# Token loads first, and one set of products for key and query routing logits, in the opening of an attention and routing kernel

**Profile.** One profiled execution on the slowest core, in us unless ns is written; L12 is line 12 of the kernel. 1 busy time (PEld: TensorE's weight loads), 2 busy tenths in 40 slices (PEclk: granted clock), 3 DMA queues, 4 the chain that ended last, 5 costly groups with the idle time before them and its releaser, 6 DMA issues.

```text
span 776.9 us, 17339 instructions
## 1 busy us (share of the span) xinstructions
PE 731.4 (94%) x6062; PEld 562.4 (72%) x6068; DVE 477.9 (62%) x1076; ACT 420.9 (54%) x1527; POOL 225.2 (29%) x309
## 2 busy tenths in 40 slices
PE   4999999999999899999999999789999999999996
PEld 3778788878886566666666667668778787787875
DVE  5433333369886787777777764575665656656563
ACT  3344444432224567667776774475665756657462
POOL 3130000000003797776677741021312211001011
PEclk9999999999999999999999998999999999999997
DMA  8601000000001323333333330000000000000001
GB/s 250 285 1 56 0 0 0 0 0 0 2 0 43 91 60 81 88 83 86 84 83 85 85 86 1 1 12 8 17 4 14 10 8 2 0 0 0 0 1 55
DMA packets 26063, 32.69 MB, mean 42 GB/s; under 512 B 7056, under 2 KB 15760, under 8 KB 25360
## 3 DMA queue, kind: packets, MB, share of 16 engines
q1 hardware_dynamic: 24720, 29.25, 13.6%
q0 software_dynamic: 1280, 2.62, 1.3%
HBM read 12.98 MB, written 2.10 MB: 19 GB/s over the span
## 4 chain that ended last, share of the span: by engine, by line
PE 57%; DVE 10%; issue 9%; POOL 8%; ACT 6%; POOLq 6%; DVEq 2%; DMA 1%; SPq 1%; ACTq 0%
PE ps L735 9%; PE ps L747 9%; PE ps L999 7%; PE ps L1059 6%; POOLq L570 4%; PE ps L1026 4%; PE ps L722 4%; PE ps L1042 4%; PE ps L716 4%; ACT stage L1282 3%; POOL early L562 3%; DVE stage L1622 2%; PE ps L1035 2%; POOL early L581 2%; POOLq L572 2%
## 5 line engine op out<-in xcount | busy, mean ns | idle before, releaser
L562 POOL TENSOR_TENSOR early<-stage 128x512 f32<-128x512 f32 x64 | 89.0, 1412 | 55.6 <-DVE stage L1622 38.5
L1282 ACT ACTIVATE stage<-ps,nmB 128x128 f32<-128x128 f32 x256 | 90.2, 381 | 22.3 <-DVE nmB L1655 21.8
L1338 ACT ACTIVATE early<-ps,nmC 128x128 f32<-128x128 f32 (+1 forms) x224 | 77.7, 363 | 43.4 <-DVE dnC L1718 43.3
L747 PE MATMUL ps<-stage 128*128 128x128 f32 (+2 forms) x448 | 86.1, 321 | 1.4 <-DVE stage L1520 1.2
L735 PE MATMUL ps<-stage,early 128*128 128x128 f32 (+2 forms) x448 | 86.4, 321 | 0.0
L735 PEld LDWEIGHTS ps<-stage,early 128*128 128x128 f32 x448 | 65.2, 191 | 24.5 <-issue 15.5
L747 PEld LDWEIGHTS ps<-stage 128*128 128x128 f32 x448 | 65.5, 191 | 12.1 <-issue 1.9
L1026 PEld LDWEIGHTS ps<-stage,early 128*128 128x128 f32 x448 | 55.5, 191 | 25.5 <-issue 25.5
L1227 ACT ACTIVATE stage<-ps 128x512 f32<-128x512 f32 x64 | 31.4, 491 | 65.2 <-PE ps L735 65.2
L1042 PE MATMUL ps<-early,stage 128*128 128x512 f32 (+1 forms) x112 | 59.2, 610 | 4.3 <-ACT early L1350 4.3
L1026 PE MATMUL ps<-stage,early 128*128 128x128 f32 (+1 forms) x448 | 60.0, 280 | 3.3 <-DVE early L1691 2.5
(11 more groups left out here) (196 smaller groups left out, 1495.1 us busy)
## 6 DMA issues: line engine op xcount, KB each, us to landing
early<-early SPq DMA_DIRECT2D x256, 64.0 KB, 2.0
x<-in_x SPq DMA_DIRECT2D x4, 256.0 KB, 4.4
stage<-in_cq SPq DMA_DIRECT2D x1, 1024.0 KB, 7.2
stage<-in_ck SPq DMA_DIRECT2D x1, 1024.0 KB, 9.1
stage<-in_cv SPq DMA_DIRECT2D x1, 1024.0 KB, 11.1
stage<-in_co SPq DMA_DIRECT2D x1, 1024.0 KB, 13.1
early<-in_wqk SPq DMA_DIRECT2D x1, 1024.0 KB, 14.3
xrows<-xhat SPq DMA_DIRECT2D x1, 1024.0 KB, 5.2
```

Of the source, the lines that this page charges most:

```text
L562: pool.tensor_tensor(to, a, b, (ALU.subtract, ALU.add)[f]).then_inc(rot_in, 1)
L747: t = pe.matmul(ps[:, b, q0:q1], vN[:, b % 2, m, :], simA[:, b % 2, s, at:at + q1 - q0], start=False, stop=False, skip_group_check=True)
L1282: t = act.activation(pB[:, u % 2, at, :], ps[:, 4 + h, i * P:(i + 1) * P], ACT.Exp, bias=nmB[:, u % 2, at:at + 1], accum_out=rsB[:, u % 2, ...
L1338: act.activation(pC[:, k, hg, 0:n], ps[:, 5 + k, hg * P:hg * P + n], ACT.Exp, bias=nmC[:, k, hg:hg + 1], accum_out=rsC[:, k, hg:hg + 1])
```

**Old kernel.**

| | us |
|---|---|
| median of 3 executions | 778.88 (778.61 to 780.72) |
| the profiled execution, its own time | 778.74 |
| its span in the profile | 776.9 |
| TensorE busy | 731.4 (94%) |
| VectorE busy | 477.9 (62%) |
| ScalarE busy | 420.9 (54%) |
| GpSimd busy | 225.2 (29%) |

**Computes.**

```python
def layer0(x, Wq, Wk, Wv):                      # x (4, 512, 128)
    Q, K, V = (jnp.einsum('bnd,hed->bhne', x, w) for w in (Wq, Wk, Wv))
    scores = jnp.einsum('bhne,bhme->bhnm', Q, K)
    sim = jnp.where(causal, jax.nn.relu(scores), 0.0) / n
    return x + jnp.einsum('bhnm,bhmv->bnv', sim, V)

def router(x, routing_tokens, mask, num_tokens):
    s = jnp.einsum('bnd,gd->bgn', x, routing_tokens)      # the routing logits
    scores = coor_descent(s, k, mask[:, None, :])         # 20 iterations
    sel_scores, sel_idx = jax.lax.top_k(scores, num_tokens)
    ...
ctx = jnp.broadcast_to(x[:, None, :-W, :], (b, nwins, nctx, d)).reshape(b * nwins, nctx, d)
xw = x.reshape(b, n // W, W, d)[:, 1:].reshape(b * nwins, W, d)
q_idx, q_scores, queries, q_sel_mask = router(xw, rt_q, qmask, 32)
_, kv_scores, key_values, kv_sel_mask = router(ctx, rt_kv, ctx_mask, 128)
```

**Modification.** The four token loads are issued first, ahead of the query and key weights of the first layer. The routing tokens of the queries get 8 columns (group, batch) in the same weight tile as those of the keys, at columns 64 to 71, and the four products run over all 512 tokens; the 56 query products are gone. VectorE copies the 8 query rows to a tile RU, and SyncE spreads them with seven small transfers (8 rows of 64 values each) to the 56 query rows of RS. TensorE's first head waits for VectorE to have read the logits (logits_in); the maximum over RS and the start of the router (r_start) come later, in VectorE's program behind the first unit of stage A. The value weights are turned behind the logits rather than ahead of the tokens. GpSimd writes 12 columns of weight tiles rather than 24.

```diff
--- before.py
+++ after.py
@@ -34,6 +34,7 @@
 KV_SETS = WQ - KV_W0
 KV_ROWS = KV_SETS * B * G
 Q_ROWS = WQ * B * G
+RT_ROWS = 64 + G * B
 Q_AT = 64
 NEG = -1.0e30
 TAKEN = -3.0e38
@@ -205,8 +206,7 @@
         bv, o = part(stage, o, [PAIRS, D])
         aq, o = part(stage, o, [HA, D])
         ak, o = part(stage, o, [HA, D])
-        RTk, o = part(stage, o, [B, KV_ROWS])
-        RTq, o = part(stage, o, [WQ * B, Q_ROWS])
+        RT, o = part(stage, o, [B, RT_ROWS])
         o = 5120
         before_routed = o
         nkb, o = part(stage, o, [G, PAIRS, H])
@@ -313,6 +313,8 @@
         w_in = sem("w_in")
         nulls_out = sem("nulls_out")
         logits = sem("logits")
+        logits_in = sem("logits_in")
+        s_spread = sem("s_spread")
         r_start = sem("r_start")
         r_u = sem("r_u")
         r_l = sem("r_l")
@@ -420,7 +422,7 @@
         block = ctx.enter_context(nc.Block())
 
 
-        J_GA, J_WV, J_XNT, J_XLNT, J_END = 0, 2, 4, 8, 12
+        J_GA, J_XNT, J_WV, J_XLNT, J_END = 0, 2, 6, 8, 12
 
         STEP_HEADS = NITER // UNITS
         NU = B * PAIRS
@@ -441,11 +443,9 @@
                 sp.dma_start(aq[:, heads, :], dram["Wq"][heads].rearrange("h e d -> e h d")).then_inc(s_wa[half8], 16)
                 sp.dma_start(ak[:, heads, :], dram["Wk"][heads].rearrange("h e d -> e h d")).then_inc(s_wa[half8], 16)
 
-            load_x(0)
-            load_x(1)
+            for b in range(B):
+                load_x(b)
             load_scores(0)
-            load_x(2)
-            load_x(3)
             load_scores(1)
             sp.dma_start(ident[:], dram["ident"]).then_inc(s_ident, 16)
             sp.dma_start(rtq[:], dram["rt_q"]).then_inc(s_rtw, 16)
@@ -467,6 +467,10 @@
             for t, name, landed in ((cq, "cq", s_wc), (ck, "ck", s_wc), (cv, "cv", s_wo), (co, "co", s_wo)):
                 sp.dma_start(t, dram[name]).then_inc(landed, 16)
             sp.dma_start(wqk_in.rearrange("p a k h f d -> p a (k h f d)"), dram["wqk"]).then_inc(s_wqk, 16)
+            sp.wait_ge(logits_in, 1)
+            for w in range(WQ):
+                sp.dma_start(RS[Q_AT + G * B * w:Q_AT + G * B * (w + 1), 0:W],
+                             RU[Q_AT:Q_AT + G * B, W * w:W * (w + 1)]).then_inc(s_spread, 16)
             sp.wait_ge(s_xhat, B)
             sp.dma_start(xrows.rearrange("(c p) d -> p c d", p=P), xhat[:]).then_inc(s_rows, 16)
 
@@ -495,26 +499,23 @@
         def _(pool):
             pool.memset(nkb, 0.0).then_inc(s_cleared, 1)
             pool.memset(nvb, 0.0).then_inc(s_cleared, 1)
-            pool.memset(RTk, 0.0).then_inc(s_cleared, 1)
-            pool.memset(RTq, 0.0).then_inc(s_cleared, 1)
+            pool.memset(RT, 0.0).then_inc(s_cleared, 1)
             pool.memset(zerob[:], 0.0)
             pool.wait_ge(s_ident, 16)
             pool.tensor_copy(identb[:], ident[:])
             pool.drain().then_inc(s_zero, 1)
-            pool.wait_ge(s_cleared, 4)
+            pool.wait_ge(s_cleared, 3)
             pool.wait_ge(s_rtw, 32)
-            flat = RTk.rearrange("p b r -> p (b r)")
+            flat = RT.rearrange("p b r -> p (b r)")
+
+            def diagonal(at, column):
+                return pool.tensor_copy(flat[:, at:at + (B - 1) * (RT_ROWS + 1) + 1:RT_ROWS + 1],
+                                        column.broadcast_to([P, B]))
             for w in range(KV_W0, WQ):
                 for g in range(G):
-                    at = kv_row(w, g, 0)
-                    pool.tensor_copy(flat[:, at:at + (B - 1) * (KV_ROWS + 1) + 1:KV_ROWS + 1],
-                                     rtk[:, g:g + 1].broadcast_to([P, B]))
-            flat = RTq.rearrange("p c r -> p (c r)")
-            for w in range(WQ):
-                for g in range(G):
-                    at = w * B * Q_ROWS + q_row(w, g, 0)
-                    last = pool.tensor_copy(flat[:, at:at + (B - 1) * (Q_ROWS + 1) + 1:Q_ROWS + 1],
-                                            rtq[:, g:g + 1].broadcast_to([P, B]))
+                    diagonal(kv_row(w, g, 0), rtk[:, g:g + 1])
+            for g in range(G):
+                last = diagonal(Q_AT + g * B, rtq[:, g:g + 1])
             last.then_inc(s_rt, 1)
 
             pool.wait_ge(prep_in, J_GA + 2)
@@ -666,13 +667,7 @@
                     t = pe.matmul(to[:, k * D:(k + 1) * D], aq[:, 4 * j + k, :], ak[:, 4 * j + k, :],
                                   start=True, stop=True)
                 t.then_inc(prep_out, 1)
-            pe.wait_ge(s_wb, 16)
             pe.wait_ge(s_ident, 16)
-            for j in range(2):
-                to = job(J_WV + j)
-                for k in range(4):
-                    t = pe.transpose(to[:, k * P:(k + 1) * P], bv[:, 4 * j + k, :], ident[:])
-                t.then_inc(prep_out, 1)
             for b in range(B):
                 to = job(J_XNT + b)
                 pe.wait_ge(s_xn, b + 1)
@@ -682,21 +677,20 @@
             pe.wait_ge(prep_in, J_XNT + B)
             pe.wait_ge(s_rt, 1)
             for b in range(B):
-                t = pe.matmul(ps[0:KV_ROWS, 1, 0:CTX], RTk[:, b, :], xnT[:, b, 0:CTX],
-                              start=(b == 0), stop=(b == B - 1))
+                t = pe.matmul(ps[0:RT_ROWS, 1, :], RT[:, b, :], xnT[:, b, :], start=(b == 0), stop=(b == B - 1))
             t.then_inc(logits, 1)
+            pe.wait_ge(s_wb, 16)
+            for j in range(2):
+                to = job(J_WV + j)
+                for k in range(4):
+                    t = pe.transpose(to[:, k * P:(k + 1) * P], bv[:, 4 * j + k, :], ident[:])
+                t.then_inc(prep_out, 1)
             for b in range(B):
                 to = job(J_XLNT + b)
                 pe.wait_ge(s_xh2, b + 1)
                 for k in range(BLK):
                     t = pe.transpose(to[:, k * P:(k + 1) * P], xh2[:, b * BLK + k, :], ident[:])
                 t.then_inc(prep_out, 1)
-            for w in range(WQ):
-                for b in range(B):
-                    t = pe.matmul(ps[Q_AT:Q_AT + Q_ROWS, 2, 0:W], RTq[:, w * B + b, :],
-                                  xnT[:, b, W * (w + 1):W * (w + 2)],
-                                  start=(w == 0 and b == 0), stop=(w == WQ - 1 and b == B - 1))
-            t.then_inc(logits, 1)
             pe.wait_ge(g_loaded, 1)
             pe.wait_ge(prep_in, J_END)
             pe.wait_ge(s_wv, 16)
@@ -824,7 +818,7 @@
                     if more and (jobs or first):
                         a_v(nh, nb)
                     if first and b == 1:
-                        pe.wait_ge(r_start, 1)
+                        pe.wait_ge(logits_in, 1)
                     if first and b > 0:
                         clear_sums(b)
                     a_sums(h, b, 0)
@@ -1194,13 +1188,13 @@
                 return to[:, at:at + 7:2, :]
 
             evacuate(J_GA, 2, GA)
-            evacuate(J_WV, 2, wv)
             for b in range(B):
                 act.activation(xnT[:, b, :], job(J_XNT + b), ACT.Copy).then_inc(prep_in, 1)
             act.wait_ge(s_var, 2)
             act.activation(tmp3[:, 1:3, :], var3[:, 1:3, :], ACT.Ln)
             act.drain()
             act.activation(rs3[:, 1:3, :], tmp3[:, 1:3, :], ACT.Exp, scale=-0.5).then_inc(s_ln, 1)
+            evacuate(J_WV, 2, wv)
             act.wait_ge(s_const, 16 * N_CONST)
             for b in range(B):
                 act.activation(xlnT[:, b, :], job(J_XLNT + b), ACT.Identity, bias=lnb[:, 0:1],
@@ -1479,17 +1473,13 @@
             dve.wait_ge(s_const, 16 * N_CONST)
             dve.memset(RS[:], 0.0)
             dve.drain()
-            qrows = slice(Q_AT, Q_AT + Q_ROWS)
+            qrows, qeach = slice(Q_AT, Q_AT + Q_ROWS), slice(Q_AT, Q_AT + G * B)
             dve.tensor_copy(RS[qrows, W:], rmask[qrows, W:])
-            dve.wait_ge(logits, 2)
+            dve.wait_ge(logits, 1)
+            dve.tensor_copy(RU[qeach, :], ps[qeach, 1, W:N])
             dve.tensor_tensor(RS[0:KV_ROWS, :], ps[0:KV_ROWS, 1, 0:CTX], rmask[0:KV_ROWS, :], ALU.add)
-            dve.tensor_copy(RS[qrows, 0:W], ps[qrows, 2, 0:W])
-            dve.drain()
-            dve.tensor_reduce(rsmax[:], RS[:], AX.X, ALU.max)
             dve.memset(rm[:], 0.0)
-            dve.drain()
-            dve.nop().then_inc(r_start, 1)
-
+            dve.drain().then_inc(logits_in, 1)
 
             def new_bound(i):
 
@@ -1594,6 +1584,10 @@
                             t = dve.tensor_scalar(xhat[:, k, :], xn[:, k, :], rs3[:, 2, k:k + 1], 2.0**20,
                                                   ALU.mult, ALU.mult)
                         t.then_inc(s_xhat, 1)
+                        if b == 0:
+                            dve.wait_ge(s_spread, 16 * WQ)
+                            dve.tensor_reduce(rsmax[:], RS[:], AX.X, ALU.max)
+                            dve.drain().then_inc(r_start, 1)
                     if steps and not (first and b == 0):
                         descend(4 * h + b)
                     if late is not None:
```

**After the run.** New time over old: 0.9971, so close to no change.

| | kernel before | changed kernel |
|---|---|---|
| median, us (lowest to highest) | 778.61 (774.96 to 781.36) | 776.01 (773.84 to 779.02) |
| executions | 21 | 21 |
| ratio of the times, 95% interval | | 0.9971 (0.9957 to 0.9985) |
| the profiled execution, its own time, us | 778.74 | 774.83 |
| its span, us | 776.9 | 773.0 |

The changed kernel is faster by 0.29%, with an interval of 0.15% to 0.43%: 1.2 to 3.3 us.

The account below looks back on a forecast made before the run. TensorE was taken as busy almost without a break from stage A, which starts about 2.0 us earlier; after ScalarE's wait for the router 1.4 us are kept. 778.9 - 1.4 = 777.5 us, range 775.9 to 779.2.

Parts of the forecast that it names:

- The start of stage A: End of the opening on TensorE: first product at about 27.4 us before the change, forecast about 2.0 us earlier.
- the cost of turning the value weights: Opening, behind the key products: about 1.7 us, forecast to eat most of the lead of VectorE's earlier chain.
- ScalarE's last evacuation: End of the opening on ScalarE: forecast to end at 25.3 us still, as before the change.
- The token statistics: Opening, VectorE: with all tokens loaded first, their 2.51 us wait should shrink to about 0.4 us.
- the chain of VectorE: Opening, VectorE's work with all tokens loaded first: forecast to run 2.1 us earlier.
- The small transfers and the wait for them: Behind the large weights: spread rows at 35.5 us, router at 36.3 us, ScalarE waits 0.6 us, TensorE keeps 1.4 us.
- The sum: Whole kernel: 778.9 us less the 1.4 us that TensorE keeps, 777.5 us.
- The other side: Small transfers land 4 us later than put, ScalarE then TensorE stand still, 781.5 us; a slower result got chance 0.07.

**Why the prediction was right in its sum and wrong in its terms.**

The main cause of the measured gain is an earlier opening. Stage A is the part of the kernel that starts when the opening ends, and the product of its third batch is the first one that was late because of the seven small transfers. Over the traces of the two kernels, stage A starts at 24.90 us on average in the changed kernel and at 27.86 us in the kernel before: 3.0 us earlier. A new wait gives 1.3 us of that back (the distance from the start to the product of the third batch grows from 12.75 us to 14.05, 13.20 and 14.95 us), so that 1.6 us are kept (third batch at 38.97 us on average, 40.61 before). Measured were 778.61 us before and 776.01 us after, ratio 0.9971 with an interval of 1.2 to 3.3 us, and in a second comparison 0.9965 with 1.4 to 4.0 us. The 1.6 us lie within both.

The total follows the opening in its sign in every variant that was timed. With the token loads first and the value weights turned later, but the products not merged, the third batch came at 38.50 us and the ratio was 0.9970; with the merged products alone at 39.02 us and 0.9978 (0.9956 to 1.0); with the whole change and the small transfers issued ahead of the last large load at 38.14 us and 0.9954; the kernel before against itself gave 0.9992 (0.9974 to 1.001). With the products for the logits done twice in the changed kernel, stage A started at 28.23 us, the third batch came at 40.99 us, and the kernel took 779.89 us where the kernel before took 777.51 (ratio 1.0020, 1.0002 to 1.0038). The mean granted clock was 0.990 against 0.993 in that comparison, so it shows the sign and not the size.

- **The start of stage A, forecast 2.0 us earlier: mis-sized.** In the first pair of traces it was 2.5 us, on average 3.0. The step that failed is the cost of turning the value weights at their new place, put at 1.7 us. That was their duration at the old place (1.65 us); behind the logits the same eight transposes took 1.04 us. ScalarE's last evacuation therefore ended at 24.76 us, not at the forecast 25.3. Why they took less there is shown below the list. A smaller part of the difference is the reading of the start in the kernel before: 27.4 us in the forecast, 27.56 in the trace.
- **One late execution of the kernel before is in the average.** In it TensorE waited 1.69 us for the load of the value weights, its transposes of the tokens took a median of 417 ns where another trace has 273, and stage A started at 28.80 us. Without it stage A starts 2.6 us earlier and 1.3 us are kept. In the new order the transposes of the tokens no longer stand behind that load, which the forecast did not count as a gain.
- **The parts.** Against the first trace of the kernel before, the reorderings alone (tokens loaded first, value weights turned later) brought the product of the third batch forward by 1.8 us, the merged products alone by 1.3 us. Together they can give more than either: with the small transfers ahead of the last large load it was 2.2 us, in a trace whose tokens came 0.3 us late. In the change as it stands the wait takes that back, and the ratio of the reorderings alone, 0.9970, is that of the whole change, 0.9971: no measured time shows a gain from merging the products.
- **The token statistics: near.** Their wait was forecast to shrink from 2.51 to 0.4 us, and became 0.87 us; the chain of VectorE runs 1.8 us earlier, where 2.1 were forecast.
- **The small transfers and the wait for them: the mechanism was right, its size a single number where there is a range.** The forecast had the router start at 36.3 us and ScalarE wait 0.6 us. In three traces of the changed kernel ScalarE's first exponential came at 36.70, 35.44 and 37.51 us, after waits of 1.33, 0.48 and 2.23 us. The cause was shown by issuing the seven transfers ahead of the last large load: the maximum over the rows came at 33.55 us, right behind VectorE's own work, and every wait was gone. With the router's maximum as late as 36.83 us, the opening kept only 0.4 us.
- **The sum: near, by two errors that cancel, which is luck.** 1.4 us were forecast; the openings give 1.6 on average, from terms of 3.0 and 1.3 us where 2.0 and 0.6 stood. The measured gain is 2.6 us by the medians and 2.3 us by the ratio, and the 776.01 us lie 0.1 us inside the range, which ended at 775.9. What lies between 1.6 and 2.6 us is not attributed. The interval allows it to be scatter: the changed kernel's three openings alone span 2.1 us, and the kernel before's four span 1.3.
- **The other side (781.5 us, transfers landing 4 us later than put at 35.5 us) didn't come.** The latest maximum was at 36.83 us. But the risk was of the right kind: each microsecond by which the transfers came later was a microsecond off the gain.

The value weights took 1.65 us at the old place though nothing was waited for there: each transpose took longer. Here are the transposes in the kernel before and in the changed one, and then, in the kernel before, four products of the same shape at its end, where the granted clock is 0.50 (durations in ns, lowest, median and highest, then the starts in us):

```profile
L674 PE MATMUL ps<-ident,stage x8: 273/421/421, 12.6 to 13.9; 128*128 128x128 f32 x8
```

```profile
L686 PE MATMUL ps<-ident,stage x8: 272/272/273, 20.4 to 21.1; 128*128 128x128 f32 x8
```

```profile
L1149 PE MATMUL ps<-stage x4: 421/421/422, 768.6 to 769.7; 128*128 128x128 f32 x4
```

Ahead of 13.8 us TensorE was thus at the pace of its lower clock level, and at the new place at that of the higher one. The profile's figure of the granted clock is 1.00 in both stretches; in the first 14 us the durations contradict it. The 1.7 us of the forecast were the price at the lower level.

Two things that look like the change in the two profiles are not. The spans of the first pair differ by 3.9 us, of which 1.2 are the opening. About 1.6 us are a longer stretch at half clock at 480 us in the kernel before (mean granted clock 0.66 over 480 to 490 us, against 0.83), and 1.1 us are its last 16 products, at 0.64 us in each row of two products where full clock has 0.39. The kernel before, profiled again, had 0.83 at 480 us, and in two of its four traces the last products ran at full clock. The changed kernel, profiled again, had 0.69 over 480 to 490 us and was at 0.50 once more from 497 to 503 us. So the first loss is met in both kernels and is of the execution. The second was met in two of the four traces of the kernel before and in that of the merged products alone, but in none of the three of the changed kernel: it isn't there each time, and whether it is rarer in the changed kernel stays open.

Of the small transfers, the trace of the changed kernel shows that the queue's traffic is nearly over when their landing is still awaited (us, then busy times of the engines, granted clock, DMA share, GB/s):

```profile
32.00:33.00 1.00, 1.00 (x13) 0.88 (x13) 1.00 (x4) 0.00 (x0) 0.00 (x0) 1.00 0.54 198
33.00:34.00 1.00, 1.00 (x17) 0.88 (x14) 0.32 (x2) 0.17 (x1) 0.00 (x0) 1.00 0.05 5
34.00:35.00 1.00, 1.00 (x5) 0.68 (x5) 0.00 (x0) 1.00 (x3) 0.00 (x0) 1.00 0.00 0
```

The maximum that waits for the small transfers starts at 36.02 us. The trace's records of DMA packets say where the time goes. The seven transfers are 56 packets of 256 bytes. In the three traces of the changed kernel the last of them ends at 33.7, 32.8 and 35.2 us, and the maximum starts 2.3, 1.9 and 1.6 us behind it. With the seven transfers issued ahead of the last load the last packet ends at 31.1 us. So the scatter of the wait is for the most part that of the moment at which the packets get their turn. The Trainium skill, page "DMA: Bandwidth & Descriptors", section "Queues, rings and completion order", says that on each DMA engine the descriptors of a ring are taken in order. By that rule small transfers issued behind the large loads get their turn on a DMA engine only behind the loads' share of it; the trace with the small transfers put ahead of the last load agrees, with the maximum at 33.55 instead of 36.02 us. The same page, section "Anatomy of one DMA — SWDGE (gpsimd) path", puts the fixed cost of a transfer at about 2 us, most of it for the confirmation that the last byte has arrived. It says this of transfers issued by GpSimd; here SyncE issues them, and the traces show nearly the same, the 1.6 to 2.3 us from the end of the last small packet to the start of the maximum.

**What to carry to other kernels.**

Before work is moved from an engine to small transfers, see what the queue still holds at that moment: here the work that waits for seven transfers of 2 KB started 1.2 to 3.3 us later when they stood behind a last 1 MB load that nobody needed yet, and this ate 0.5 to 2.2 us of a 2.5 to 3 us gain; issuing them ahead of that load took the wait away and made nobody else wait in the trace. A gain of one or two microseconds is judged by a point of the timeline just behind the change and by the distance between two such points, in more than one trace of each kernel, since loads land at other times in each execution. And a step that moves has the duration that its new place gives it, not that of its row. Here eight transposes took 1.65 us at the old place, early in the kernel, and 1.04 us at the new one, as TensorE went at half its later pace at first; comparing the duration of a single product (421 ns against 272 ns) with that of the same shape later in the trace shows it beforehand.

**What the runs showed of the hardware that was not expected.**

- The landing of the same small transfers behind the same loads differed by 2.1 us among three executions (the maximum that waits for them at 34.76, 36.02 and 36.83 us), while the rest of the opening agreed within 0.4 us (start of stage A at 24.66 to 25.07 us). The last packet of the transfers ended between 32.8 and 35.2 us, and the maximum started 1.6 to 2.3 us behind it.
- TensorE's first products run at half pace without the rows of the granted clock showing it: most products of one shape take 421 ns up to 13.8 us in the kernel before and 272 ns from there on, and the granted clock reads 1.00 on both sides. In its other three traces the first quick product starts at 14.2, 14.5 and 18.7 us, in the changed kernel's at 13.7, 11.8 and 14.1 us.
- A fall of the granted clock where stage C begins differs in length among executions of one kernel: over 480 to 490 us the mean was 0.66 or 0.83 in different traces of the kernel before, for a difference of about 1.6 us in what followed, and 0.83 or 0.69 in those of the changed kernel. The last 16 products, after 0.69 us of idle time, ran at either level in the kernel before. The Trainium skill, page "TensorE: Matmul & The Clock Gate", section "What's actually happening", has two states of the clock gate, 1.2 and 2.4 GHz, and none between them; that agrees with 2 us stretches of 0.50 and of 1.00 in these traces, means between them being those of stretches that hold both.
